# Two lane buffers in float16 and other places for the reciprocals in a recurrent layer

### Which function is being tuned?

```python
xn = layernorm(x)
prev = concatenate([xn[:, 1:2], xn[:, :-1]], axis=1); xx = prev - xn
r = (xn + xx*tm_r) @ Wr.T;  k = (xn + xx*tm_k) @ Wk.T
v = (xn + xx*tm_v) @ Wv.T;  g = sigmoid((xn + xx*tm_g) @ Wg.T)
w = exp(-exp(time_decay));  eu = exp(time_first)
def step((a, b), (kt, vt)):          # over the tokens, per channel
    ek = exp(kt)
    out = (a + eu*ek*vt) / (b + eu*ek)
    return (w*a + ek*vt, w*b + ek), out
attn = sigmoid(r) * scan(step, k, v)
s = layernorm(attn * g @ Wo.T) * ln_g + ln_b
ffn = silu(xn @ ternary(Wf).T * scale + bias)
y = x + s * ffn
```

### What was edited?

The two DRAM tensors and the row buffers that feed them become float16, and so do `ekb` and `vkb`, of which there are now two each, used in turn. GpSimd's loads of lane l wait for the product of lane l-2. The reciprocal of lane l stands ahead of group min(4+3l, 63) instead of group 2l (7, 10, ..., 28 instead of 2, 4, ..., 16), and the places of the products and of the lanes in VectorE's order follow.

```diff
-    sek = nc.dram_tensor("sek", [CH, 128, T_ALL], F32).ap()
-    svd = nc.dram_tensor("svd", [CH, 128, T_ALL], F32).ap()
+    sek = nc.dram_tensor("sek", [CH, 128, T_ALL], F16).ap()
+    svd = nc.dram_tensor("svd", [CH, 128, T_ALL], F16).ap()
...
-              "rowst": [ec(nc.sbuf_tensor("g1row%d" % i, [128, T_ALL], F32))
+              "rowst": [ec(nc.sbuf_tensor("g1row%d" % i, [128, T_ALL], F16))
...
-        ekb = ec(nc.sbuf_tensor("r_ekb", [128, CH, LANE], F32))
-        vkb = ec(nc.sbuf_tensor("r_vkb", [128, CH, LANE], F32))
+        ekb = [ec(nc.sbuf_tensor("r_ekb%d" % i, [128, CH, LANE], F16))
+               for i in range(2)]
+        vkb = [ec(nc.sbuf_tensor("r_vkb%d" % i, [128, CH, LANE], F16))
+               for i in range(2)]
...
-            SR[l] = min(2 * l, NG - 1)
+            SR[l] = min(4 + 3 * l, NRG - 1)
             PQ[l] = min(max(PC[l] + 1, SR[l] + 1), NG)
...
-                if l >= 1:
-                    key = ("q", l - 1) if l - 1 >= 1 else ("core", 0)
+                if l >= 2:
+                    key = ("q", l - 2) if l - 2 >= 1 else ("core", 0)
                     e.wait_ge(sem["sv"], b["sv"] + svord[key])
...
-                e.dma_start(ekb[:, :, :],
+                e.dma_start(ekb[l % 2][:, :, :],
                             sek[:, :, sl_].transpose([1, 0, 2])
...
         def lane_core(e, l):
+            eb, vb = ekb[l % 2], vkb[l % 2]
...
                         inc(e.tensor_tensor(wkv_sb[:, :, sl_],
-                                            vkb[:, :, :], ekb[:, :, :],
+                                            vkb[l % 2][:, :, :],
+                                            ekb[l % 2][:, :, :],
                                             OP.mult), "sv")
...
                 for l in recip_at.get(g, []):
+                    eb = ekb[l % 2]
                     e.wait_ge(sem["sden"], b["sden"] + l)
-                    e.activation(ekb[:, :, :], ekb[:, :, :], AF.Ln)
+                    e.activation(eb[:, :, :], eb[:, :, :], AF.Ln)
                     e.drain()
-                    inc(e.activation(ekb[:, :, :], ekb[:, :, :],
+                    inc(e.activation(eb[:, :, :], eb[:, :, :],
                                      AF.Exp, scale=-1.0), "srd")
```

More of the change, by code:

```diff
@@ L848, in _ @@
                 stp = "st%d" % (l % 2)
-                e.dma_start(ekb[:, :, :],
+                e.dma_start(ekb[l % 2][:, :, :],
                             sek[:, :, sl_].transpose([1, 0, 2])
                             ).then_inc(sem[stp], 16)
-                e.dma_start(vkb[:, :, :],
+                e.dma_start(vkb[l % 2][:, :, :],
                             svd[:, :, sl_].transpose([1, 0, 2])
@@ L859, in lane_core @@
             e.drain()
-            e.tensor_tensor(vkb[:, :, :], ekb[:, :, :],
-                            vkb[:, :, :], OP.mult)
+            e.tensor_tensor(vb[:, :, :], eb[:, :, :],
+                            vb[:, :, :], OP.mult)
             e.drain()
@@ L866, in lane_core @@
                 e.tensor_tensor_scan(za[:, ci, 1:1 + LANE], w_rep[:, ci, :],
-                                     vkb[:, ci, :], carry_a[:, ci:ci + 1],
+                                     vb[:, ci, :], carry_a[:, ci:ci + 1],
                                      OP.mult, OP.add)
@@ L870, in lane_core @@
                 e.tensor_tensor_scan(zb[:, ci, 1:1 + LANE], w_rep[:, ci, :],
-                                     ekb[:, ci, :], carry_b[:, ci:ci + 1],
+                                     eb[:, ci, :], carry_b[:, ci:ci + 1],
                                      OP.mult, OP.add)
@@ L882, in lane_core @@
                 for ci in range(CH):
-                    e.scalar_tensor_tensor(vkb[:, ci, :], vkb[:, ci, :],
+                    e.scalar_tensor_tensor(vb[:, ci, :], vb[:, ci, :],
                                            eu_sb[:, ci:ci + 1],
@@ L887, in lane_core @@
                     last = e.scalar_tensor_tensor(
-                        ekb[:, ci, :], ekb[:, ci, :],
+                        eb[:, ci, :], eb[:, ci, :],
                         eu_sb[:, ci:ci + 1], zb[:, ci, 0:LANE],
```

### Where does the old version spend its time?

How to read it: one execution, slowest core, us unless ns; L and a number is a source line. 1 busy time by engine, 2 the same in 40 slices (tenths; PEclk the granted TensorE clock), 3 DMA queues, 4 the chain that set the end, 5 groups by cost and what they waited for, 6 DMA issues and landing times. The chain is left out here.

```text
span 1653.3 us, 12161 instructions; the slowest of 8 cores (1618.1 to 1653.3 us)
## 1 busy us (share of the span) xinstructions
PE 830.7 (50%) x3834; PEld 363.0 (22%) x3834; DVE 598.8 (36%) x993; ACT 469.3 (28%) x628; POOL 108.2 (7%) x182
## 2 busy tenths in 40 slices
PE   2442210289465999994072222222449687887300
PEld 0110000145232454441031000000114233332000
DVE  0158985000001056700446655555412000000397
ACT  4532222121211212221231132112433333436421
POOL 0012221000000000111000000000000000000001
PEclk9655555589787999997586565666679899999655
DMA  3458887854647367613741142113364344420187
GB/s 107 124 157 250 262 243 232 233 168 133 185 133 217 127 175 199 178 39 83 232 127 51 51 134 69 51 51 95 97 189 103 114 127 125 117 89 0 38 253 217
DMA packets 83456, 230.54 MB, mean 139 GB/s; under 512 B 11200, under 2 KB 11200, under 8 KB 83392
## 3 DMA queue, kind: packets, MB, share of 16 engines
q1 hardware_dynamic: 54432, 139.57, 31.9%
q0 software_dynamic: 19744, 72.36, 12.4%
q10 hardware_dynamic: 9216, 17.83, 3.3%
HBM read 176.24 MB, written 49.28 MB: 136 GB/s over the span
## 5 line engine op out<-in xcount | busy, mean ns | idle before, releaser
L991 PE MATMUL rgo_ps<-mov_rg,rgo_wbf 128*128 128x512 bf16 x1024 | 244.8, 404 | 362.5 <-ACT sr_sb L957 250.6
L392 PE MATMUL g1ps<-mov_kv,g1wbf 128*128 128x512 bf16 (+1 forms) x1536 | 260.3, 334 | 109.8 <-DMA mov_kv<-sxk 44.9
L991 PEld LDWEIGHTS rgo_ps<-mov_rg,rgo_wbf 128*128 128x128 bf16 x1024 | 104.6, 103 | 502.7 <-issue 397.4
L820 ACT ACTIVATE rgo_wbf<-rgo_mw 128x512 bf16<-128x512 f32 x192 | 120.0, 633 | 289.9 <-DMA rgo_mw<-wr 107.6
L392 PEld LDWEIGHTS g1ps<-mov_kv,g1wbf 128*128 128x128 bf16 x1536 | 132.7, 101 | 237.3 <-issue 121.6
L991 PE MATMUL rgo_ps<-wkv_sb,rgo_wbf 128*128 128x512 bf16 x512 | 115.7, 390 | 20.7 <-ACT sr_sb L967 12.0
L392 PE MATMUL g1ps<-xn_sb,g1wbf 128*128 128x512 bf16 x512 | 112.2, 382 | 5.2 <-DVE g1wbf L253 5.2
L256 DVE CAST g1wbf<-g1mwstg 128x1024 bf16<-128x1024 f32 x24 | 16.7, 694 | 244.8 <-PE g1ps L392 93.0
L320 ACT ACTIVATE g1row<-g1ps 128x512 f32<-128x512 f32 (+1 forms) x96 | 44.7, 492 | 147.7 <-PE g1ps L392 132.1
L560 PE MATMUL ps_sc<-fs_a,ones 128*1 128x512 f16 x64 | 32.2, 608 | 89.9 <-ACT fs_a L605 89.9
L991 PEld LDWEIGHTS rgo_ps<-wkv_sb,rgo_wbf 128*128 128x128 bf16 x512 | 51.0, 100 | 85.5 <-issue 28.8
(11 more groups left out here) (118 smaller groups left out, 869.1 us busy)
## 6 DMA issues: line engine op xcount, KB each, us to landing
g1mwstg<-wf SPq DMA_DIRECT2D x64, 512.0 KB, 5.5
g1mwstg<-wk SPq DMA_DIRECT2D x32, 512.0 KB, 6.5
g1mwstg<-wv SPq DMA_DIRECT2D x32, 512.0 KB, 4.8
rgo_mw<-wr SPq DMA_DIRECT2D x64, 256.0 KB, 3.3
rgo_mw<-wg SPq DMA_DIRECT2D x64, 256.0 KB, 3.5
rgo_mw<-wo SPq DMA_DIRECT2D x64, 256.0 KB, 3.2
xstg<-x SPq DMA_DIRECT2D x16, 576.5 KB, 4.4
sek<-g1row POOLq DMA_DIRECT2D x16, 576.0 KB, 3.1
```

Source lines behind the costliest of these rows:

```text
L392: mm = e.matmul(bank[:, :t1 - t0], wbf[hh % 2][:, ic, oc * 128:(oc + 1) * 128], s["mov"][:, ic, t0:t1], start=(ic == 0), stop=(ic == CH - 1))
L820: e.activation(wbf[ss % 2][:, ic, :], mwstg[jj % 2][:, :], AF.Copy).then_inc(sem["scs"], 1)
L991: mm = e.matmul(bank[:, :t1 - t0], wbf[ss % 2][:, ic, oc * 128:(oc + 1) * 128], phs[p]["mov"][:, ic, t0:t1], start=(ic == 0), stop=(ic == ...
```

### How long did it take before?

| what | value |
|---|---|
| time, median of 2 runs | 1650.23 us (1648.47 to 1651.99) |
| the profiled execution | 1654.85 us; span of its slowest core, 1, 1653.3 us |
| spans of the cores | 1618.1 to 1653.3 us |
| busy, share of the span | PE 50%, VectorE 36%, ScalarE 28% |
| granted clock, 1050 to 1100 us and 1250 to 1300 us | 0.66 and 0.96 |
| PE busy in the same two stretches of 50 us | 14.75 and 41.80 us |
| ScalarE's reciprocals (table load of the first and of the last) | 865.04 and 1173.68 us |
| a lane's loads, from issue to landing, median | ekb 8.5 us, vkb 10.8 us |
| VectorE waiting for vkb's load, 9 times | 126.6 us |
| ScalarE waiting for row stores in group 1, 3 times | 15.3 us |

### What was expected?

Bound from 865 to 1180 us by an eight-lane chain round three engines; the g operand's load 105 us earlier, plus perhaps some 5 us from halved row stores, gave 1543 us, range 1518 to 1572.

### Did it help?

New time over old: 0.9334, so faster.

The changed kernel takes 1542.29 us (median of 11 runs, 1533.42 to 1575.95), the kernel before 1650.31 us (10 runs, 1645.94 to 1707.84): 108 us less by the medians. The ratio is 0.9334, with a 95% interval of 0.9292 to 0.9376, which makes 110 us.

The account below looks back on a forecast made before the run.

Parts of the forecast that it names:

- The turn: Stage for r, g and o: one lane's product end to the next falls from 42.6 to about 29 us.
- The walk over ScalarE's order: ScalarE in the r phase: eight reciprocals at about 865 to 1107 us, four evacuations, g operand's load near 1111.
- The new places matter as much: Reciprocals one lane per three groups: two cast batches, about 32 us each, fall between reciprocals; matters as much as the rest.
- Float16: VectorE's multiply and TensorE's product in each turn: 16-bit operands take about 1.2 us each instead of 2.3.
- 5 us in group 1: Stage before r, g and o: halved row stores may give some 5 us more.
- 105 us were forecast up to the g load: End of the r phase: load of the g operand begins near 1111 instead of 1216.23 us, 105 us earlier.
- Behind the g load: After the g operand's load begins: nothing changes, and casts bound the kernel as before.
- The route to no gain: Lane loads' 256-byte pieces slow weight loads, cast batches grow 20 us or more, prefetched lane late: near 1640 us; no separate chance.

Follow-up runs that it names:

- the one experiment made for it: Changed kernel with GpSimd holding lane 2's two loads until lane 1's product is done, instead of issuing them after lane 0: two runs, 1545.71 and 1608.41 us.

### Why was the prediction right, and where not?

**The main cause.** The recurrence was a chain of eight lanes through three engines, met by ScalarE in its fixed order, and the change shortens it. From the first load of the r operand to that of the g operand it took 442.8 us before and 341.5 after, 101 us less, where the whole kernel became 108 us faster (1650.31 to 1542.29 us; 110 by the ratio, 0.9334). Along the three changes, in the order float16, second buffers, new places, those 442.8 us fell to 397.4, 355.4 and 341.5: 45, 42 and 14 us. In another order the shares differ: the places alone saved 25, two float32 buffers on top of them 50, float16 last 27. Each part was undone or made alone in a kernel of its own except the second buffers, whose share is a difference of two such kernels; each number is from one execution, with 6 to 14 us between its cores. The cause is thus shown in three parts, and they overlap.

**The turn.** The prediction took 11.48 us of waiting for the load off a turn of 42.6 us and 1.1 us each off multiply and product, and said about 29 us. (The issue of the load, which it names beside the wait, is already inside the 11.48 us.) The turn measured 29.04 to 29.31 us. The Trainium skill ("VectorE: DVE Perf Modes", section "The perf-mode tier table") gives a `tensor_tensor` with 16-bit operands twice the rate of one in float32, 1224 against 2293 ns for 2048 elements; the traces agree, 1225 against 2293 ns. The scans in the same chain took 0.46 us each with either type of buffer.

**The walk over ScalarE's order.** The prediction wrote down what ScalarE does in order and added up the times. It put the seven other reciprocals 41, 70, 111, 140, 169, 213 and 242 us after the first; they came 42, 71, 114, 143, 173, 213 and 243 us after it. The g operand's load was said to begin 246 us after the first reciprocal and began 249 us after it (351.8 before, same core). The 3 us lie behind the last reciprocal, where 4 us were forecast and 6.5 passed: two table loads of 1.28 us, Ln and Exp of 1.91 each. Batches of casts were sized at 32 us from one read after the lanes' end and took 33 to 36 us while lanes loaded beside them, yet the three steps with a batch in them come to 126 us in the forecast and in the trace, so something else in them was put too high by as much.

**"The new places matter as much."** The prediction said this of moving the reciprocals, beside the buffers and float16. This step failed. With the places alone the kernel took 1620.03 us, 28 less than before; with them undone in the changed kernel, the path to the g load was 14 us longer, and the time about 22 (ratio 0.9470). They hide the third batch of casts behind a lane (38.4 to 3.2 us at the end), but the same batch then lengthens the stretch between the first and last reciprocal, from 226.3 to 244.9 us. The prediction's own numbers said so: over the old places its walk has five turns of 29 us, two steps of 41, then a batch of 32 and 4 us, which puts the g operand's load at 1128 us, only 17 behind its 1111. Moving work off a chain's end pays only for the part that the chain's other waits cover.

**Float16 was mis-sized as a term.** The prediction priced it at two VectorE instructions of a turn, some 2 us a turn, and 5 us in group 1, 20 us in all. Alone it saved 50 us (1598.74 us); put back to float32, the changed kernel took 26 to 39 us more. What was missing: with one buffer the wait for a lane's load fell by another 3.5 us in a turn; the stretch from the stage's start to the first reciprocal, all casts that wait for weights, fell from 95.5 to 85.8 us; and in the changed kernel the three steps with casts were 3.9, 0.9 and 3.2 us shorter than with float32 (core 5). With two buffers more lanes load early, which took part of that back: 93.4 us in the changed kernel, 104.4 with the same buffers in float32. In group 1 the term held: 439.7 to 443.4 us in the three float16 kernels measured, 446.3 to 446.4 in the three of float32, though the cores of one kernel lie up to 15 us apart here.

**Why the total was right all the same.** In part this was luck. The walk began from the measured first reciprocal and let it stand, and in the changed kernel it nearly did (95.5 to 93.4 us), because three things that the prediction didn't weigh met there: float16 took 9.7 us off, the earlier loads of the second buffers gave 4.9 back (85.8 to 90.7) and the new places 2.7 (to 93.4). And the 3.5 us that float16 takes off the wait in a turn count for nothing once a second buffer takes away the whole wait. So 105 us were forecast up to the g load and 101 measured, 5 for group 1 and about 4 measured. Behind the g load, where nothing was to change, some 9 us more were gained (291.9 to 282.5 us). The float32 kernels with new places show it too (285.0 and 281.0), so it isn't the type alone; what it is was not settled.

**The route to no gain** that the prediction named was that pieces of 256 bytes slow the weights beside them by 20 us a batch. Batches took 33 to 36 us against 37 before (core 5), and no turn of the changed kernel waits for a lane's load: no such thing.

**What bounds it now.** In the changed kernel TensorE ends the r phase early and stands until ScalarE, which must first do a batch of casts and two reciprocals, comes to issue the next operand's load. And a batch of casts, which lengthened a step by about 3 us when the turn was 43 us (46.0 and 46.6 us, core 5), lengthens it by 12 to 14 now that the turn is 29. Timeline of TensorE, core 5 after:

```profile
1021.38 8.52 PE L996 MATMUL rgo_ps<-mov_rg,rgo_wbf 128*128 128x512 bf16 x32 [16.35 <-ACT sr_sb L962]
1109.80 57.02 PE L996 MATMUL rgo_ps<-mov_rg,rgo_wbf 128*128 128x512 bf16 x256 [79.91 <-DMA mov_rg<-sxg]
```

A wait of 79.91 us on one transfer takes the place of several waits for ScalarE. The transfer isn't what takes so long, it is issued late: only 19.3 us of the 79.91 lie behind its first issue at 1090.54 us.

### What carries over to other kernels?

When one engine in fixed order serves two streams, write down its order and walk it with the measured turn of the slower stream: it gave every reciprocal within 4 us on core 5. Ask of a moved batch not only what it leaves but what it now stands in front of; here 21 of the 35 us came back (18.6 between the reciprocals, 2.7 ahead of the first), and 11 of 36 with single buffers. And price a smaller type at every place where its bytes share a path, the start of a stage with nothing to hide behind above all, not only at the instructions that get shorter.

### What did the runs show of the hardware?

- Halving the bytes of a load at the same number of pieces (512 to 256 bytes each, 2048 of them) cut the median time from issue to landing from 10.6 to 7.5 us, not by half. Tile view of the v buffer, core 5, before:

```profile
DMA to landing us min/median/max: 9.7/10.6/19.7
```

and with float16 alone:

```profile
DMA to landing us min/median/max: 6.9/7.5/12.3
```

  The Trainium skill ("DMA: Bandwidth & Descriptors", section "Specifications") gives 512 bytes as the least transfer for full rate. The trace agrees in that bytes per us fell (1.05 MB in 10.6 us against 0.52 MB in 7.5 us), but the smaller load was still the quicker one. A fixed part in each load's time would show the same, so this doesn't test the figure.
- Up to the first reciprocal, each 1.05 MB of lanes asked for more cost about 5 us with the old places: 85.8 us with 2.1 MB, 90.7 with 3.1 and 95.5 with 4.2. With the new places it was 91.6 us with 2.1 MB, 93.4 to 94.2 with 3.1, 99.9 with 4.2 and 104.4 with 6.3. That fits transfers that share one rate, but the one experiment made for it, the step from 94.2 to 91.6, was inconclusive.
- The tensor_tensor_scan and scalar_tensor_tensor instructions took as long as before (0.46 and 0.35 us each) with one input, and the output of the second, in float16; their other inputs and the scans' outputs were float32 in all kernels, so nothing is shown for operands that all have 16 bits. ScalarE's Ln and Exp didn't get shorter either (1.91 us each).
